# Loading the widening's weights ahead of the first batch's shifted rows, and turning the sixth pair's probabilities ahead of the first widening unit

**Profiler page.** The page is one execution under the profiler, slowest core; times in us unless marked ns, Lnnn a source line. Parts: engine busy times, 40 slices in busy tenths (PEclk is TensorE's granted clock), DMA queues, the critical chain, the costliest instruction groups (busy, mean ns, idle before and its releaser), DMA issues. The chain is left out here.

```text
span 2221.0 us, 51804 instructions
## 1 busy us (share of the span) xinstructions
PE 2064.1 (93%) x17400; PEld 1717.6 (77%) x17400; DVE 1716.8 (77%) x4874; ACT 1394.2 (63%) x4026; POOL 545.4 (25%) x317
## 2 busy tenths in 40 slices
PE   5999999999998989999799979997999979997988
PEld 4778877878875767888688868886888868886877
DVE  6787787786774788898689858986888868986883
ACT  3676576576572366766567646765676666764663
POOL 2111111111011523232323222322323222322220
PEclk9999999999999999999999989999999989998999
DMA  3000000000102110201110110211020112011010
GB/s 116 12 5 1 12 6 1 12 6 1 31 1 100 35 39 14 70 13 32 52 51 25 33 54 13 70 33 53 12 70 13 33 54 70 13 32 44 13 32 20
DMA packets 50017, 72.10 MB, mean 32 GB/s; under 512 B 9429, under 2 KB 36869, under 8 KB 49541
## 3 DMA queue, kind: packets, MB, share of 16 engines
q1 hardware_dynamic: 47429, 64.30, 9.6%
q10 hardware_dynamic: 2368, 4.98, 0.6%
HBM read 51.58 MB, written 2.10 MB: 24 GB/s over the span
## 5 line engine op out<-in xcount | busy, mean ns | idle before, releaser
L2652 POOL TENSOR_TENSOR rnorm<-norm_floor,half_loc 128x32 f32<-128x32 f32 x48 | 300.5, 6261 | 587.3 <-DVE norm_floor L2267 389.0
L1718 PE MATMUL ps_loc<-w_high,xT 128*128 128x512 f32 x1152 | 379.2, 410 | 0.7 <-ACT qk L2029 0.6
L2050 ACT ACTIVATE prob_loc<-prob_loc,top_loc 128x128 f32<-128x128 f32 x768 | 299.2, 402 | 43.5 <-DVE top_loc L2331 41.5
L718 ACT ACTIVATE prob<-prob,new_top 128x256 f32<-128x256 f32 x512 | 252.1, 495 | 0.0
L1718 PEld LDWEIGHTS ps_loc<-w_high,xT 128*128 128x128 f32 x1152 | 203.8, 188 | 51.3 <-issue 9.3
L2331 DVE CUSTOM_DVE_ANT_0 prob_loc<-ps_loc,const,rnorm 128x128 f32<-128x128 f32 x768 | 218.7, 344 | 27.6 <-PE ps_loc L1757 25.4
L1718 PE MATMUL ps_loc<-w_low,xT 128*128 128x512 f32 x576 | 228.5, 397 | 0.0
L923 DVE CUSTOM_DVE_ANT_0 prob<-ps_cross,bias 128x256 f32<-128x256 f32 x512 | 184.7, 420 | 20.9 <-PE ps_cross L494 11.3
L2042 ACT ACTIVATE qT_loc<-ps_loc 128x512 f32<-128x512 f32 x96 | 56.9, 598 | 228.9 <-PE ps_loc L1737 228.8
L1795 PE MATMUL ps_loc<-wo,qT_loc 128*128 128x256 f32 x768 | 169.8, 379 | 1.3 <-ACT qT_loc L2064 1.3
L1179 POOL TENSOR_TENSOR o<-o,alpha 128x1024 f32<-128x1024 f32 x32 | 61.0, 1906 | 427.9 <-DVE o L962 334.6
(11 more groups left out here) (214 smaller groups left out, 4955.6 us busy)
## 6 DMA issues: line engine op xcount, KB each, us to landing
w_raw<-in_ffn_Wqkv_dram SPq DMA_DIRECT2D x24, 512.0 KB, 5.7
w_raw<-in_ffn_Wqkv_dram SPq DMA_DIRECT2D x24, 256.0 KB, 3.9
wo<-in_ffn_Wo_dram SPq DMA_DIRECT2D x24, 256.0 KB, 3.6
v_mid<-v_even SPq DMA_DIRECT2D x24, 256.0 KB, 3.4
v_mid<-v_odd SPq DMA_DIRECT2D x24, 256.0 KB, 3.5
w<-in_ffn_W_dram SPq DMA_DIRECT2D x12, 341.0 KB, 3.9
w<-in_ffn_W_dram SPq DMA_DIRECT2D x6, 640.0 KB, 4.9
ctx_raw<-in_ctx_dram SPq DMA_DIRECT2D x12, 256.0 KB, 2.7
```

The costliest lines, as they stand in the source:

```text
L718: ins = act.activation(prob[:, t, h, :], prob[:, t, h, :], ACT.Exp, bias=new_top[:, t, h:h + 1], scale=-1.0, accum_out=chunk_sum[:, t, h:h ...
L1718: ins = pe.matmul(ps[:, DENSE + j % 2, :], xT[:, px, kk, t * P:(t + 1) * P], wqkv[pw][:, kk, col:col + 512], start=kk == 0 and n == 0, sto ...
L2050: ins = act.activation(pr, pr, ACT.Exp, bias=top[:, h, t:t + 1], scale=-1.0, accum_out=total[:, h, t:t + 1])
L2652: pool.tensor_tensor(rnorm[:, b % 2, t, :], norm2_floor[:, :], half[:, :], ALU.pow).then_inc(rnorm_done, 8)
```

**Old kernel.**

- time, median of 3 (lowest to highest): 2220.77 us (2217.3 to 2221.8)
- time of the profiled execution: 2222.82 us
- its span: 2221.0 us
- TensorE matmul busy: 2064.1 us, 93%
- TensorE weight load busy: 1717.6 us, 77%
- VectorE busy: 1716.8 us, 77%
- ScalarE busy: 1394.2 us, 63%
- GpSimd busy: 545.4 us, 25%
- granted TensorE clock, mean: 0.973

**Computes.**

```python
for i in range(DEPTH):                       # DEPTH = 6
    x = attn_layer(shift_tokens(x), Wqkv[i], q_scale[i], k_scale[i], Wo[i]) + x
    x = ffn_layer(shift_tokens(x), ln_g[i], ln_b[i], W1[i], b1[i], W2[i], b2[i]) + x

def ffn_layer(x, g, bln, W1, b1, W2, b2):
    mu = x.mean(-1, keepdims=True)
    var = ((x - mu) ** 2).mean(-1, keepdims=True)
    xn = (x - mu) / jnp.sqrt(var + 1e-05) * g + bln
    hg = xn @ W1 + b1
    a, gate = jnp.split(hg, 2, -1)
    return a * jax.nn.gelu(gate, approximate=False) @ W2 + b2
```

**Modification.** On SyncE the loading of the feed-forward weights is cut in two: the widening's weights are issued ahead of the first batch's shifted rows, and the bias and the narrowing's weights stay behind them. On TensorE the turn of pair 5 stands ahead of the first widening unit instead of between the first and the second. The work is the same.

```diff
-            def ffn_weights(L, i):
+            def widening_weights(L, i):
                 sp.wait_ge(f_full, L)
                 k.load_layer_weights(sp, i, "w1")
+
+            def narrowing_weights(L, i):
                 sp.wait_ge(b2_done, L)
                 k.load_bias(sp, i)
                 sp.wait_ge(f2_full, L)
...
                 middle(L, 1)
+                if not first:
+                    widening_weights(L, i)
                 shift(L, 0)
                 if not first:
-                    ffn_weights(L, i)
+                    narrowing_weights(L, i)
...
                 if turn:
                     turn_x(L + U * (b + 2), (b + 2) % B)
+                turn_probs(a, 5)
                 if ffn:
                     widen(f, fb, 0, turn)
-                turn_probs(a, 5)
-                if ffn:
                     widen(f, fb, 1, turn)
                 out(a, L, b, 2)
```

**After the run.** The edit saved 3.4% of the run time.

The changed kernel takes 2144.94 us (median of 4 runs, 2142.5 to 2145.54) against 2221.28 us before, measured beside it (2217.3 to 2222.37). The ratio is 0.9657, with a 95% interval of 0.9641 to 0.9674: 76 us less. The profiled execution took 2145.24 us with a span of 2143.4 us.

What follows compares the result with a forecast made beforehand. TensorE was taken to set the pace, busy 93% of the span. From 2221.28 us before, 70 us for the stall, zero for the early turn and 2 us held back for shifted rows gave 2153 us, range 2143 to 2169.

Steps and rivals of the forecast that it cites:

- The main cause: Second slot's query and key turns, every layer but the first: load issued ahead of the shift removes TensorE's stall, 70 us.
- The size: Stall from TensorE's first turns to the scores: 17.8 us less 3.8 for undisturbed turns, 14.0 us in each of 5 layers.
- The times inside the step: Load issued about 1052.5 us, ScalarE's split starting 7.3 us later and ending near 1062.6, ahead of turns at 1064.3.
- The two small terms: Sixth pair's early turn, counted zero within 8 us either way, and 2 us left for shifted rows coming just in time.
- the early turn of the sixth pair's probabilities: TensorE, ahead of the first widening unit: fills one wait but then waits for VectorE and ScalarE; zero, within 8 us.
- The wait for the low part (xnT_low): First widening unit's wait on TensorE, 9.3 us over 22 times, claimed to be filled by the sixth pair's turn.
- The 2 us kept back for shifted rows: Allowance of 2 us for shifted rows that, issued behind the moved load, then come just in time.
- The strongest way to slower: Early turn holds up every slot 3.5 us more than filling gives back, 80 us in 23 slots, near 2231 us; slower 0.02.

**Why the prediction was right.**

**The main cause, foretold and shown.** A slot is the work on one of a layer's four batches. At its beginning TensorE turns (transposes) the queries and keys, ScalarE copies the turned queries out, and TensorE goes on to the scores. The kernel lost its time because SyncE's fixed order put the load of the widening's weights behind the shifted rows, which wait for the end of a layer's first slot. ScalarE splits these weights into a high part and the rest before it copies the next slot's queries, so it sat idle for some 22 us, and TensorE stood still for 12.5 to 13.1 us once in each of five layers. With the load alone moved the kernel took 2150.49 us against 2218.32, and the second slots of those layers fell from 351.0 us in all to 281.8; in the changed kernel to 279.7. A place in between shows the two links of the chain: with the load issued at the slot's end, but ahead of the shifted rows, the wait was 6.64 us and the time 2184.13 us.

ScalarE kept to its order with turned queries ready for it: in the second layer of the kernel before TensorE's first 16 turns were done at 1066.2 us, and the split, which stands first, began at 1075.39. By the Trainium skill, "TensorE: Matmul & The Clock Gate", section "Architectural detail: the array is 16× 32×32, not 1× 128×128", ScalarE and VectorE are strict first-in-first-out queues; this trace agrees, with 22.43 us of idling in which nothing passed the split, more than 9 of them with queries ready.

**The size: 14.0 us a layer forecast, 13.8 measured for the load alone.** The prediction took the distance from the first turns to the scores, 17.8 us, less 3.8 us for undisturbed turns. Over the five second slots the load alone gave 69.2 us, and load and turn together 71.3, or 14.3 a layer. It was right to take this distance and not the 12.6 us of waiting: in the kernel before, the 16 turns behind the wait took 3.34 us, where the first 16 had taken 1.91.

```profile
1078.82 3.34 PE L1737 MATMUL ps_loc<-const,qk 128*128 128x128 f32 x16 [12.61 <-ACT qT_loc L2042]
```

The granted clock shows why. Here are these turns and the scores behind them, by stretch (us, busy us and count of PE, PEld, DVE, ACT and POOL, granted TensorE clock, DMA share, GB/s):

```profile
1078.82:1082.16 3.34, 3.34 (x20) 3.17 (x22) 0.69 (x1) 1.45 (x3) 3.34 (x3) 0.57 0.00 0
1082.16:1090.00 7.84, 7.84 (x91) 6.10 (x91) 6.57 (x38) 6.47 (x22) 0.70 (x2) 1.00 0.00 0
```

After TensorE had done nothing for 12.6 us, the clock was 0.57 in the mean over these turns, for most of that time at the lower of its two levels, 1.2 GHz and not 2.4; for the scores it was back at 1.00. In the five layers these 16 turns took 3.3 to 3.7 us, so that 1.4 us or more of each stall was matmul time. It counts as busy time: TensorE's busy time in the second slot of the third layer was 57.37 us before, 55.49 with the load alone moved, and 54.98 with both.

**The times inside the step held too.** From issue to ScalarE's start 7.3 us were forecast and 7.16 measured in the second layer (1049.19 to 1056.35); the split was to end about 1.7 us ahead of the turns and ended 1.8 us ahead (1059.11, 1060.92).

**The two small terms were mis-sized.** The prediction's sum was 68 us, and 76 were measured, near the fast end of its range. For the early turn of the sixth pair's probabilities (one of eight pairs of heads) it counted zero, as one wait exchanged for another; with that turn alone moved the ratio gave 2.4 us (0.4 to 4.4). Where it may come from can be seen in the list of what TensorE and its weight load sat idle for ahead of the widening. Before:

```profile
  DVE kT_loc L2404: 14.9, 30
  DVE xnT_low L2396: 13.6, 40
  ACT xnT_loc L2074: 10.3, 21
```

After:

```profile
  DVE kT_loc L2407: 4.7, 12
  ACT xnT_loc L2077: 4.4, 2
```

The wait for the low part (xnT_low) went, as foretold, and the turns of probabilities took over waits for VectorE's normalised probabilities and ScalarE's copies, which on their line grew from 24.7 us to 66.9. But the first row fell too, which the prediction left out. The third widening unit waits for the first gated product (kT_loc). In the first slot of the second layer, counted from the turn of the normalised rows, ScalarE's copy of the sixth pair came at 5.10 us instead of 5.41, the gate behind it at 7.04 instead of 7.33, and the third unit at 8.18 instead of 8.44. These lists add weight loads, which overlap matmuls, to matmuls, so their sums are not time; the slot lengths are. That this order on ScalarE is where the gain comes from is read from the traces; no run isolates it.

The 2 us kept back for shifted rows that would come just in time were not needed: VectorE's wait for the shifted rows grew only from 2.1 us to 3.9 in all, and the second slots ran no longer than the others. With zero in place of this term and 2.4 us for the turn, the sum is 72.4 us, at the low edge of the 72 to 80 us that the interval of the ratio allows. No run assigns the rest. Two things bear on it: in the profiles the stretch ahead of the first layer, where nothing was changed, came out 2.5 us shorter by scatter, and the kernel before took 2221.28 us in the 4 runs beside the changed kernel but 2218.32 in 15 runs beside the experiments.

The strongest way to slower, the early turn holding up each slot by 3.5 us, did not occur: the first slots of layers 2 to 6 took 55.3 to 55.4 us after and 55.5 to 55.7 before.

**What to carry to other kernels.**

Here the load's issue was set by what stood ahead of it on SyncE, and not by when its place was free: it came 16.1 us after the last matmuls that read the place had begun, and 0.59 us after them once it was moved. Where an engine waits long for a DMA, compare the issue with the instruction that freed the place. To price such a stall, take the distance between two fixed points with and without it, not the wait alone: TensorE came back at a granted clock of 0.57, and the slots lost 13.8 us for a wait of 12.8 in the mean. And look for the slack: between its last gate at the end of that slot and the first turned queries ScalarE had 12 us in the changed kernel (1049.59 to 1061.64), so that the wait for the load and the split, 9.5 us, fit in whole.

**What the runs showed of the hardware.**

The shifted rows were slow to issue: their two transfers held SyncE for 5.3 to 5.5 us, where four transfers of the widening's weights, 1.3 MB, took it about 2 us. Most of that stands at the smaller one: the first, of 127 KB, was issued in 0.8 us; the second, a single row of 0.5 KB behind it, took 4.5 to 4.7 us, and 5.6 to 7.6 where, with the load at the slot's end, the weights' load had been issued just ahead of both. Whether it is the first that holds up the second, no run isolates. While the shifted rows moved, before the weights' load, the DMA share was 0.06 (1302.70 to 1304.61 us of the kernel before), about one of sixteen engines. The Trainium skill, "DMA: Bandwidth & Descriptors", section "Why a DMA increments its semaphore by 16 and not by 1", says that a copy of 127 partitions goes to a single engine, as 127 has no divisor up to 16 but one; the share of 0.06 agrees, and the copy here is of 127 partitions.

The loss of clock was about the same for a short and a long wait. After waits of 12.5 to 13.1 us, in the kernel before, 16 turns took 3.3 to 3.7 us at a mean granted clock of 0.52 to 0.57 in the five layers; after waits of 6.6 to 7.3 us, with the load at the slot's end, they took 3.4 to 3.7 us at 0.52 to 0.57.
